# VectorE's attention step reordered: normalisation, residual and norm sums between the two halves of the row maxima

## The chip, the cores and the metric

The kernel runs on one NeuronCore of a Trainium2 chip, as one launch. The metric is device time in microseconds, from launch to end. Five engines work from their own instruction streams and meet only in semaphores: TensorE (PE; its weight loads are shown as PEld), VectorE (DVE), ScalarE (ACT), GpSimd (POOL) and SyncE (SP), which issues every DMA of this kernel.

## The reference, cut to what matters

Four layers follow one another on x, a tensor of 32 x 128 x 128 in fp32 (32 items of 128 tokens, 128 features), conditioned by a 32 x 128 vector. Layer 0 is a graph attention and isn't touched. The other three are transformer layers:

```python
# layer 1: 16 heads, causal; layer 3: 8 heads; each with an MLP of 512 hidden features
xm = layernorm(x) * (1 + scale) + shift
x  = x + gate * (softmax(q @ k.T) @ v @ Wproj + b)
x  = x + gate2 * (gelu(layernorm_mod(x) @ W1 + b1) @ W2 + b2)
# layer 2: 16 heads, and in place of an MLP a second, modulated norm of x
h1 = attention(h) @ Wp.T + bp + hidden
x  = gamma * layernorm(h1) + beta + h1
```

In the kernel's own numbering (`l.n`) the three attentions are 0 ("l1", 16 heads, causal), 1 ("l2", 16 heads, followed by the norm) and 2 ("l3", 8 heads). This text calls them layer 1, layer 2 and layer 3.

## The kernel before

Each attention is a software pipeline over the 32 items, written out by hand for each engine. All engines run the same numbered steps; in step s a stage with lag L works on item s - L, if that lies in 0 to 31. The lags stand in one line each: `S_MT = 1` (row maxima turned), `S_S2 = 3` (scores for the exponentials), `S_PV = 4`, `S_NR = 5` (normalisation), `S_OT = 6` (output turned), `S_Y = 7` (output product and residual), and for layer 2 alone `S_NS = 8` (sums of the norm on DVE), `S_NV = 9` (variance and shift on POOL), `S_NX = 10` (normalised row on ACT), `S_NA = 11` (scale, shift and add on POOL). An engine works through its step in program order. Nothing but semaphores and this order decides when something runs.

**PE, in a step of layers 1 and 2** (`attend_pe`): `score_qk(0)` (two PSUM banks, four heads each, L1799; in layer 1 with mask products, L1772, ahead), `score_kq(0)` (L1826), `turn_max` (L1846), `turn_heads` (L1897), `score_qk(1)`, `score_kq(1)`, `turn_o` (L1857), `out_product` (L1868), `product_v` (32 small products, L1884). The q-k scores of an item fill four banks, of which two exist: `score_qk(1)` waits until DVE has taken the maxima of the first two, and `score_qk(0)` of the next step until it has taken those of the last two. Layer 3 has two banks an item, one for each half of the step; there `turn_o` stands ahead of the second half, and a product waits only for the maxima of the item before. `turn_heads` waits for `copy_heads` of ACT. `out_product` waits for `xadd` of the item before it, because all items share one bank, and for OT, which is a step old.

**DVE** (`attend_dve`): the maxima (`max_bank`, L1429), `split_max` (L1443, L1445), `normalise` (L1453 reciprocal, L1457 multiply; waits for `o4t`, that is for `turn_heads` of this step), `add_x` (L1467, the residual; waits for the output product `yp` and for POOL's `xb`), and in layer 2 `norm_stats` (L1477 to L1480). In steps 33, 35 and 37 `ln_rows` (L1223, L1227, L1237) of the next part follows: sums of one group of four items, and the normalised rows of the group before.

**ACT** (`attend_act`): `copy_heads` (L1107), exponentials 0 (L1077), `copy_max` (L1088), exponentials 1, `copy_o` (L1097), exponentials 2 and 3, and in layer 2 last the normalised row NT of item s - `S_NX` (L1128). NT has two buffers, so L1128 waits for `xn` of the item two before: it can't run until POOL has finished with that buffer.

**POOL** (`attend_pool`): copy of V for a later step (L822), in layers 1 and 3 the gated weights (L831), the bias added to x (L838), in layer 2 variance and shift of item s - `S_NV` (L845 to L853), and for item s - `S_NA` three operations on the full row (L860, L863, L866; the last gives `xn`). L860 waits, for the first item of each group of four, until the row pair NROW of this group has been loaded:

```python
if u % GB == 0:
    pool.wait_ge(nri[u // GB], 16 * (st.div(S_NA, 2 * GB) + 1))
```

**SP** (`attend_loads`), in each step: waits for the turned maxima (`mtc`) and sends them to SBUF rows (two DMAs, L573), then issues three loads of q and k parts for a later group (L508), every fourth step the bias and gate rows, and last in layer 2 the norm rows NROW (L557, 512 KB, two groups in two buffers). The first two groups are loaded in steps 4 and 6, the others in

```python
if l.n == 1 and st.fixed % GB == 0 and GB <= st.fixed - S_NA - 1 < B - GB:
    k = (st.fixed - S_NA - 1) // GB
    sp.wait_ge(xn, GB * k)
    load_norm_rows(k + 1, (k + 1) % 2)
```

With `S_NA = 11` and `GB = 4` these are steps 16, 20, ... 36, for groups 2 to 7. POOL reaches the first item of group 2 in step 8 + 11 = 19, of group 3 in step 23, and so on: three steps after the load is issued.

Of the kernel before, what the change touches and what calls it, by code (L numbers as in the profile page):

```python
# [16 lines left out]
B, S, D = 32, 128, 128  # L17
# [86 lines left out]
def run_steps(eng, step, n, last, first, unroll, rounds, begin=0):  # L104

    for s in range(begin, first):
        step(Step(n, s))
    if rounds:
        with eng.Fori(0, rounds) as i:
            for t in range(unroll):  # L110
                step(Step(n, None, first, unroll, i, t))
    for s in range(first + unroll * rounds, last):
        step(Step(n, s))


def build(nc, x, cond, adj, mats, cols, rows, out, stop="all"):
# [11 lines left out]
    with ExitStack() as ctx:  # L128
# [253 lines left out]
        def head_in_attention(st):  # L382

            return Step(NG, (st.fixed - B) // 2) if st.fixed in (B + 1, B + 3, B + 5) else None
# [39 lines left out]
            return not isinstance(g, int) or g + n < NG  # L424

        G_ROWS, G_TURN, G_MAIN, G_TAIL = 1, 2, 3, 4
        S_MT, S_S2, S_PV, S_NR, S_OT, S_Y = 1, 3, 4, 5, 6, 7

        S_NS, S_NV, S_NX, S_NA = 8, 9, 10, 11


        @block.sync
# [730 lines left out]
        def _(dve):  # L1163
# [229 lines left out]
            for l in LAYERS:  # L1393
                u = LN_OF[l.n]

                def project_dve(st):
                    ln_rows(u, st)
                    if not st.on(G_MAIN):
                        return
                    g, r = st.item(G_MAIN), st.mod(G_MAIN, 2)  # L1400
                    n = NG * l.n + g
                    dve.wait_ge(q1, n + 1)
                    if l.n or st.past(G_MAIN + 1):
                        dve.wait_ge(q3, n)
                    if l.biased:
                        dve.scalar_tensor_tensor(R1[:, 0, :], bank(2 + r), CS[:, 2 + l.n:3 + l.n], Q3[:, r, 0, :],
                                                 ALU.add, ALU.subtract).then_inc(sp1, 1)
                    else:
                        dve.scalar_tensor_tensor(R1[:, 0, :], bank(2 + r), l.q_scale, Q3[:, r, 0, :],
                                                 ALU.mult, ALU.subtract).then_inc(sp1, 1)  # L1410
                    dve.wait_ge(k1, n + 1)
                    if l.n or st.past(G_MAIN + 1):
                        dve.wait_ge(k3, n)
                    dve.scalar_tensor_tensor(R1[:, 1, :], bank(4 + r), c(l.name + "_k") if l.biased else 0.0,
                                             K3[:, r, 2, :], ALU.add, ALU.subtract).then_inc(spk1, 1)

                run_steps(dve, project_dve, NG, NG + G_MAIN, 4, 2, 2, HEAD)
                if stop == "p1":
                    return

                def attend_dve(st):
                    def max_bank(j):
                        if not st.on(0):
                            return
                        b, r = st.item(0), st.mod(0, 2)
                        dve.wait_ge(s1, S2_BASE[l.n] + l.banks * b + j + 1)
                        if j == 0 and st.past(2):
                            dve.wait_ge(ms2, B * l.n + b - 1)
                        dve.tensor_reduce(M[:, r, l.first[j]:l.first[j] + 4],  # L1429
                                          bank(qk_bank(l, st, j)).rearrange("p (h k) -> p h k", h=4),  # L1430
                                          AX.X, ALU.max, negate=True).then_inc(mx, 1)

                    def split_max():

                        if not st.on(0):
                            return
                        b, r = st.item(0), st.mod(0, 2)
                        m = M[:, r, 0:l.heads].rearrange("p (e g) -> p e g", g=8)
                        parts = MB[:, r, 0:2 * l.heads].rearrange("p (e c g) -> p e c g", c=2, g=8)
                        dve.wait_ge(mx, S2_BASE[l.n] + l.banks * (b + 1))  # L1440
                        if st.past(2):
                            dve.wait_ge(mt, B * l.n + b - 1)
                        dve.tensor_copy(parts[:, :, 0, :], m).then_inc(ms1, 1)  # L1443
                        dve.wait_ge(ms1, B * l.n + b + 1)
                        dve.tensor_tensor(parts[:, :, 1, :], m, parts[:, :, 0, :], ALU.subtract).then_inc(ms2, 1)  # L1445

                    def normalise():
                        if not st.on(S_NR):
                            return
                        b, r = st.item(S_NR), st.mod(S_NR, 2)  # L1450
                        o = P[:, 5, 0:32 * l.heads].rearrange("p (h c) -> p h c", c=32)
                        dve.wait_ge(o4t, B * l.n + b + 1)
                        dve.reciprocal(RD[:, r, 0:l.heads].unsqueeze(2), o[:, :, l.dh:l.vw]).then_inc(rd, 1)  # L1453
                        dve.wait_ge(rd, B * l.n + b + 1)
                        if st.past(S_NR + 2):
                            dve.wait_ge(ot, B * l.n + b - 1)
                        dve.tensor_tensor(ON[:, r, :].rearrange("p (h c) -> p h c", c=l.dh), o[:, :, 0:l.dh],  # L1457
                                          RD[:, r, 0:l.heads].unsqueeze(2).to_broadcast([128, l.heads, l.dh]),
                                          ALU.mult).then_inc(nrm, 1)

                    def add_x():
                        if not st.on(S_Y):
                            return
                        b = st.item(S_Y)
                        dve.wait_ge(yp, B * l.n + b + 1)
                        dve.wait_ge(xb, B * l.n + b + 1)
                        dve.tensor_tensor(X[:, b, :], bank(7, 0, D), X[:, b, :], ALU.add).then_inc(xadd, 1)  # L1467

                    def norm_stats():
                        if not st.on(S_NS):  # L1470
                            return
                        b, j = st.item(S_NS), st.mod(S_NS, GB)
                        dve.wait_ge(xadd, B + b + 1)
                        if st.past(S_NS + GB):
                            dve.wait_ge(nve, b - GB + 1)
                            dve.wait_ge(nmn, b - GB + 1)
                        dve.bn_stats(NSTATS[:, j, :], X[:, b, :]).then_inc(nst, 1)  # L1477
                        dve.wait_ge(nst, b + 1)
                        dve.memset(after_stats[:, j % 2:j % 2 + 1], 0.0)
                        dve.bn_aggr(NMV[:, j, :], NSTATS[:, j, :]).then_inc(nag, 1)  # L1480

                    for j in range(l.banks):
                        max_bank(j)
                    split_max()
                    normalise()
                    add_x()
                    if l.n == 1:
                        norm_stats()
                    if head_in_attention(st):
                        ln_rows(u + 1, head_in_attention(st))  # L1490

                if l.n == 1:
                    run_steps(dve, attend_dve, B, B + S_NV, B, 1, 0)
                    continue
                run_steps(dve, attend_dve, B, B + S_Y, 9, 8, 2)
                if stop == l.name + "a":
                    return

                um = LN_OF[l.n] + 1

                def group_tail(st):
                    ln_rows(um, st)
                    if l.n == 0 and head_in_groups(st):
                        ln_rows(um + 1, head_in_groups(st))
                    if st.on(G_TAIL):
                        g, r = st.item(G_TAIL), st.mod(G_TAIL, 2)
                        li = l.n // 2
                        dve.wait_ge(dn, NG * li + g + 1)
                        dve.wait_ge(mgi[r], 32 * (NG // 2 * li + st.div(G_TAIL, 2) + 1))
                        if st.past(G_TAIL + 2):  # L1510
                            dve.wait_ge(xg, NG * li + g - 1)
                        dve.tensor_tensor(GATES[:, 4 + r, :], bank(4 + r), GATES[:, r, :], ALU.mult).then_inc(yg, 1)

                run_steps(dve, group_tail, NG, NG + G_TAIL, 4 if l.n else 6, 2, 2 if l.n else 1, HEAD)
                if stop in (l.name + "m", l.name + "f"):
                    return
# [539 lines left out]
```

## Time and profile before

| | us |
|---|---|
| runs shown, median (lowest, highest) | 952.23 (949.16, 956.19) |
| profiled execution | 952.12 |
| its span, first to last instruction | 950.4 |
| busy: PE, DVE, ACT, POOL | 772.1, 646.3, 524.7, 487.8 |

Times of rows are microseconds from the span's start. The graph layer comes first; the attention of layer 1 runs from 278 (first maxima) to 446, then its MLP; the attention of layer 2 from 550 to 729, with its tail of norms; that of layer 3 from 765 to 881, and the last MLP to the end. In the attentions a step can be told in the trace by its first pair of maxima (L1429).

### The profile page before, as it was taken

The numbers are of one execution on the slowest core, as the hardware profiler recorded it, in microseconds if no ns is written. First come the engines' busy times: TensorE is split into PE (matmuls) and PEld (weight loads), VectorE is DVE, ScalarE is ACT, GpSimd is POOL, SyncE is SP. The second block draws the span as 40 slices with busy tenths as digits, with TensorE's granted clock in tenths as the row PEclk, the third lists the DMA queues.
The fourth block names the chain that finished last, engine by engine and source line by source line (L and its number), as shares of the span: only waits on it lengthen the run. The fifth ranks groups of instructions, "written<-read, shape, count | busy, mean of one in ns | idle before, by whom it ended". The sixth has DMA issues, their size and how long they took to land.

```text
span 950.4 us, 25270 instructions
## 1 busy us (share of the span) xinstructions
PE 772.1 (81%) x8558; PEld 554.0 (58%) x8558; DVE 646.3 (68%) x1770; ACT 524.7 (55%) x1139; POOL 487.8 (51%) x857
## 2 busy tenths in 40 slices
PE   4998888987757999997998748787775848888997
PEld 1566666666435777765775426555553536655675
DVE  4678978878855877775336667888865757776520
ACT  2434444343743666666556646677664746665553
POOL 7556667556850222225347632666679833334443
PEclk9998979788986999999999958999996969999899
DMA  6811111000695466621322984667420985771224
GB/s 145 236 50 50 50 42 45 12 1 8 155 264 102 84 123 111 118 51 46 67 53 62 251 189 105 105 127 138 77 55 34 251 226 125 168 157 46 63 70 116
DMA packets 63129, 99.31 MB, mean 104 GB/s; under 512 B 10202, under 2 KB 44586, under 8 KB 58410
## 3 DMA queue, kind: packets, MB, share of 16 engines
q1 hardware_dynamic: 63018, 97.86, 45.1%
q8 instruction: 67, 1.10, 0.5%
q14 instruction: 44, 0.36, 0.2%
HBM read 75.68 MB, written 21.15 MB: 102 GB/s over the span
## 4 chain that ended last, share of the span: by engine, by line
PE 32%; issue 17%; DVE 15%; DMA 13%; POOL 11%; SPq 6%; ACT 5%; DVEq 0%; POOLq 0%; ACTq 0%
DVE M L1429 7%; DMA TKf<-parts_k_l 6%; PE P L1950 5%; PE P L1942 4%; PE P L1799 4%; PE P L1884 3%; PE P L1772 2%; PE P L1826 2%; DMA TQf<-MT 2%; SPq L508 2%; POOL KBLK L730 2%; PE P L1677 2%; DMA parts_q_l<-Q3f 2%; SPq L492 2%; POOL Q3f L740 2%
## 5 line engine op out<-in xcount | busy, mean ns | idle before, releaser
L1429 DVE TENSOR_REDUCE M<-P 128x4 f32<-128x512 f32 x320 | 208.0, 685 | 84.5 <-PE P L1799 82.4
L1077 ACT ACTIVATE PROB<-P 128x512 f32<-128x512 f32 x320 | 182.3, 594 | 56.5 <-PE P L1826 53.2
L822 POOL COPY HID<-VALL 128x144 f32<-128x144 f32 (+3 forms) x96 | 30.2, 316 | 241.3 <-PE P L1884 241.1
L1799 PE MATMUL P<-TKf,TQf 49*128 49x128 bf16 (+2 forms) x1280 | 81.2, 231 | 34.2 <-DVE M L1429 21.5
L1884 PE MATMUL P<-PROB,HID 128*32 128x128 f32 x2560 | 92.8, 283 | 0.0
L1799 PEld LDWEIGHTS P<-TKf,TQf 49*128 49x128 bf16 (+2 forms) x1280 | 56.0, 101 | 58.0 <-DVE M L1429 29.3
L1826 PE MATMUL P<-TQf,TKf 51*128 51x128 bf16 (+2 forms) x1280 | 78.9, 224 | 11.1 <-DMA TQf<-MT 8.2
L1950 PEld LDWEIGHTS P<-W,HID 128*128 128x128 f32 x512 | 64.6, 191 | 28.7 <-issue 17.1
L1237 DVE TENSOR_SCALAR XH<-X,MV,RSTD 128x128 f32<-128x128 f32 (+1 forms) x160 | 66.6, 478 | 19.2 <-POOL RSTD L711 19.1
L740 POOL TENSOR_TENSOR Q3f<-Q3f,NM 128x640 f32<-128x640 f32 x32 | 40.7, 1272 | 72.5 <-DVE NM L1324 72.5
L1151 ACT ACTIVATE HID<-P,C 128x512 f32<-128x512 f32 x64 | 44.0, 687 | 59.6 <-PE P L1942 59.6
L1097 ACT ACTIVATE OT<-P 128x128 f32<-128x128 f32 x96 | 26.7, 278 | 86.2 <-PE P L1857 85.9
L1884 PEld LDWEIGHTS P<-PROB,HID 128*32 128x32 f32 x2560 | 66.1, 112 | 12.3 <-issue 1.0
L928 ACT ACTIVATE XM<-P,V 128x128 f32<-128x128 f32 x160 | 64.2, 454 | 8.9 <-PE P L1554 8.9
L1950 PE MATMUL P<-W,HID 128*128 128x128 f32 x512 | 68.9, 281 | 0.1
L986 ACT ACTIVATE HID<-Q3f 128x640 f32<-128x640 f32 x32 | 23.6, 737 | 77.5 <-POOL Q3f L740 77.5
L1826 PEld LDWEIGHTS P<-TQf,TKf 51*128 51x128 bf16 (+2 forms) x1280 | 56.2, 98 | 17.1 <-DMA TQf<-MT 9.5
L1897 PE MATMUL P<-ident,YG 128*128 128x128 f32 x320 | 57.0, 294 | 10.1 <-ACT YG L1107 8.9
L1942 PE MATMUL P<-XM,W 128*128 128x512 f32 x128 | 63.9, 602 | 0.0
L1677 PEld LDWEIGHTS P<-VB,PROB 120*128 120x128 f32 (+1 forms) x384 | 50.2, 207 | 17.7 <-issue 10.5
L1107 ACT ACTIVATE YG<-P 128x512 f32<-128x512 f32 (+1 forms) x96 | 50.8, 529 | 13.5 <-PE P L1884 13.1
L1677 PE MATMUL P<-VB,PROB 120*128 120x54 f32 (+1 forms) x384 | 51.6, 289 | 6.7 <-DVE R L1335 6.7
(208 smaller groups left out, 1822.5 us busy)
## 6 DMA issues: line engine op xcount, KB each, us to landing
PROB<-gate_rows SPq DMA_DIRECT2D x32, 256.0 KB, 4.3
parts_q_l<-Q3f SPq DMA_DIRECT2D x32, 192.0 KB, 3.7
parts_k_l<-K3f SPq DMA_DIRECT2D x32, 192.0 KB, 3.7
TQf<-parts_q_l SPq DMA_DIRECT2D x32, 192.0 KB
TKf<-parts_k_l SPq DMA_DIRECT2D x32, 192.0 KB
XM<-gate_rows SPq DMA_DIRECT2D x24, 256.0 KB, 5.3
TQf<-parts_q_l SPq DMA_DIRECT2D x40, 128.0 KB
TKf<-parts_k_l SPq DMA_DIRECT2D x40, 128.0 KB
```

What stands on the lines that cost most here:

```text
L740: pool.tensor_tensor(t, t, NM0[:, j % 2, :].unsqueeze(2).to_broadcast([128, 32, NGT]), ALU.add).then_inc(t0s, 1)
L928: act.activation(XM[:, r, S * j:S * j + S], bank(r, S * j, S * j + S), ACT.Identity, bias=V[:, VI["c" + LN[u][0]], bass.ds(b, 1)], scale=V ...
L1077: act.activation(PROB[:, r, l.first[j]:l.first[j] + 4, :].rearrange("p h q -> p (h q)"), bank(2 + j % 2), ACT.Exp).then_inc(ex, 1)
L1237: dve.tensor_scalar(XH[:, r, j, :], X[:, GB * g + j, :], MV[:, r, j, 0:1], RSTD[:, r, j:j + 1], ALU.subtract, ALU.mult).then_inc(xh, 1)
L1429: dve.tensor_reduce(M[:, r, l.first[j]:l.first[j] + 4], bank(qk_bank(l, st, j)).rearrange("p (h k) -> p h k", h=4), AX.X, ALU.max, negate= ...
L1677: last = pe.matmul(bank(2, 9 * h0, 9 * (h0 + n)), WT[0:k, j % 2, i, :], VB[0:k, j, h0:h0 + n, :].rearrange("p k c -> p (k c)"), start=True ...
L1799: last = pe.matmul(bank(qk_bank(l, st, j), 128 * i, 128 * i + 128), TQ[lo:lo + l.extra, r, h % 8, tok], TK[lo:lo + l.extra, r, h % 8, tok] ...
L1826: last = pe.matmul(bank(2 + j % 2, 128 * i, 128 * i + 128), TK[lo:lo + l.extra + 2, r, h % 8, tok], TQ[lo:lo + l.extra + 2, r, h % 8, tok] ...
L1884: last = pe.matmul(P[lo:lo + 32, 4, 128 * i:128 * i + 128], VS[:, r, h, :], PROB[:, r, h, :], start=True, stop=True, tile_position=(0, lo))
L1897: last = pe.transpose(bank(5, 128 * i, 128 * i + 128), O4[:, 128 * i:128 * i + 128], ident[:, :])
L1942: pe.matmul(bank(2 + k % 2), w(f"{l.name}_up{k}"), XM[:, r, :], start=True, stop=True).then_inc(up, 1)
L1950: last = pe.matmul(bank(4 + r, S * j, S * j + S), HID[:, r, k, S * j:S * j + S], w(f"{l.name}_down{k}"), start=(k == 0 and j == 0), stop=( ...
```

## The change

In `attend_dve` the order within a step becomes: first half of the maxima, `normalise`, `add_x`, in layer 2 `norm_stats`, second half of the maxima, `split_max`. The residual gets a lag of its own, `S_AX = 8`, one more than that of the output product, and the four lags of layer 2's norm go up by one each, to 9, 10, 11 and 12. DVE's loops end one step later. The code of the other engines isn't edited, but what they compute from `S_NS` to `S_NA` moves with these numbers: in the steps of POOL, ACT and SP too.

```diff
-        S_MT, S_S2, S_PV, S_NR, S_OT, S_Y = 1, 3, 4, 5, 6, 7
-        S_NS, S_NV, S_NX, S_NA = 8, 9, 10, 11
+        S_MT, S_S2, S_PV, S_NR, S_OT, S_Y, S_AX = 1, 3, 4, 5, 6, 7, 8
+        S_NS, S_NV, S_NX, S_NA = 9, 10, 11, 12
...
                     def add_x():
-                        if not st.on(S_Y):
+                        if not st.on(S_AX):
                             return
-                        b = st.item(S_Y)
+                        b = st.item(S_AX)
                         dve.wait_ge(yp, B * l.n + b + 1)
...
-                    for j in range(l.banks):
+                    for j in range(l.banks // 2):
                         max_bank(j)
-                    split_max()
                     normalise()
                     add_x()
                     if l.n == 1:
                         norm_stats()
+                    for j in range(l.banks // 2, l.banks):
+                        max_bank(j)
+                    split_max()
                     if head_in_attention(st):
                         ln_rows(u + 1, head_in_attention(st))
...
-                run_steps(dve, attend_dve, B, B + S_Y, 9, 8, 2)
+                run_steps(dve, attend_dve, B, B + S_AX, 9, 8, 2)
```

## Rows read from the trace of the kernel before

**Rows 1.** The page, costliest groups: busy, mean ns, idle time before and its releaser

```profile
L1429 DVE TENSOR_REDUCE M<-P 128x4 f32<-128x512 f32 x320 | 208.0, 685 | 84.5 <-PE P L1799 82.4
```

**Rows 2.** The timeline, a step of layer 1: start, duration, engine, line [idle before]

```profile
342.10 0.25 DVE L1453 RECIPROCAL RD<-P 128x16 f32<-128x16 f32 x1
...
342.59 0.28 DVE L1467 TENSOR_TENSOR X<-P,X 128x128 f32 x1
...
343.46 0.66 PE L1897 MATMUL P<-ident,YG 128*128 128x128 f32 x4
...
344.96 1.29 DVE L1429 TENSOR_REDUCE M<-P 128x4 f32<-128x512 f32 x2 [0.71 <-PE P L1799]
...
345.30 0.36 PEld L1868 LDWEIGHTS P<-WG,OT 128*128 128x128 f32 x2
...
346.79 0.09 PEld L1772 LDWEIGHTS P<-future,ident_b 64*128 64x128 bf16 x1 [0.20 <-issue]
```

**Rows 3.** The timeline, a step of layer 2

```profile
623.72 0.50 ACT L1128 ACTIVATE KF<-X,NSHIFT,NRSTD 128x128 f32<-128x128 f32 x1
623.72 0.40 PE L1799 MATMUL P<-TKf,TQf 48*128 48x128 bf16 x8
623.73 0.25 DVE L1453 RECIPROCAL RD<-P 128x16 f32<-128x16 f32 x1
...
624.84 1.27 DVE L1429 TENSOR_REDUCE M<-P 128x4 f32<-128x512 f32 x2
...
626.16 0.40 PE L1799 MATMUL P<-TKf,TQf 48*128 48x128 bf16 x8 [0.74 <-DVE M L1429]
...
628.21 0.40 PE L1799 MATMUL P<-TKf,TQf 48*128 48x128 bf16 x8
```

**Rows 4.** The chain of waits in layer 2: start, duration, what

```profile
588.90 1.28 DVE M L1429 x2
...
690.01 1.28 DVE M L1429 x2
```

**Rows 5.** The timeline, step 20 of layer 2, SP and ACT

```profile
641.34 0.39 SPq L557 DMA_DIRECT2D HID<-gate_rows  x1
...
641.69 0.50 ACT L1128 ACTIVATE KF<-X,NSHIFT,NRSTD 128x128 f32<-128x128 f32 x1
```

**Rows 6.** L557, issue to landing of its eight loads

```profile
DMA to landing us min/median/max: 4.9/5.5/8.1
```

**Rows 7.** The timeline, the end of layer 2 from step 32 on: SP, POOL, ACT

```profile
696.30 10.93 SPq L557 DMA_DIRECT2D HID<-gate_rows  x2
...
697.56 0.32 POOL L822 COPY HID<-VALL 128x144 f32<-128x144 f32 x1
...
702.23 0.20 POOL L709 TENSOR_TENSOR VE<-MV,eps 128x4 f32<-128x4 f32 x1 [1.34 <-DVE MV L1227]
...
721.11 0.19 POOL L845 TENSOR_TENSOR NVE<-NMV,eps 128x1 f32<-128x1 f32 x1
...
722.23 0.45 POOL L860 TENSOR_TENSOR KF<-KF,HID 128x128 f32<-128x128 f32 x1
...
723.29 0.45 POOL L866 TENSOR_TENSOR X<-X,KF 128x128 f32<-128x128 f32 x1
...
726.43 0.49 ACT L1128 ACTIVATE KF<-X,NSHIFT,NRSTD 128x128 f32<-128x128 f32 x1 [2.10 <-POOL X L866]
```

**Rows 8.** The timeline, the end of layer 1, from step 35

```profile
439.45 0.39 PE L1868 MATMUL P<-WG,OT 128*128 128x128 f32 x2
...
440.05 0.28 DVE L1467 TENSOR_TENSOR X<-P,X 128x128 f32<-128x128 f32 x1
...
446.68 0.63 PE L1554 MATMUL P<-ident,XH 128*128 128x128 f32 x4 [1.84 <-DVE XH L1237]
```

**Rows 9.** The timeline, a step of layer 3

```profile
825.21 0.41 PE L1897 MATMUL P<-ident,YG 128*128 128x128 f32 x2
...
826.47 0.30 PEld L1868 LDWEIGHTS P<-WG,OT 128*128 128x128 f32 x2
```

## The prediction

> **What bounds the kernel now.** I read the page first, then the timeline of one undisturbed step of each attention, then the chain of waits, then DMA landings. The page makes DVE's maxima look like a wait on TensorE [rows 1]; whether moving work around them pays depends on which side of a half step is late. Call the start of PE's `score_qk(0)` T.
>
> In layer 1 PE starts its step with "issue", not with a wait for DVE: its own products filled the second half step [rows 2]. Before the second pair of maxima DVE sat idle 0.71 us for scores. In layer 2 it is otherwise: at T DVE turned to the reciprocal, and through residual and norm sums reached the first maxima 1.11 us later (623.73 to 624.84), though the scores were there after 0.40 us; PE then waited 0.74 us at `score_qk(1)` [rows 3]. So the first half of a layer 2 step is bound by exactly the work that the change moves, and the step takes 4.49 us (623.72 to 628.21). Between the maxima of steps 9 and 31 lie 101.1 us for 22 steps [rows 4]; 22 x 4.49 is 98.8, the other 2.3 us are waits for late keys.
>
> **The moved work, layer 1.** The first maxima end at 344.25 (344.96 less the idle 0.71), and the heads are turned by 344.12, so `normalise` starts at once. Reciprocal to end of residual is 0.77 us (342.10 to 342.87): it ends about 345.05, and the next maxima wanted to start at 344.96. The 0.1 us is covered: those maxima now end at 346.35, while PE starts its next step only at 346.79. `out_product` now waits for a residual of the same step, 345.05 plus a semaphore, and stood at 345.30. Cost 0, cover 0.2 to 0.4 us; without it, 0.1 us a step [rows 2].
>
> **Layer 2.** New loop: scores 0.40 and semaphore 0.05, maxima 1.27, normalisation to norm sums 1.11, maxima 1.27 again, semaphores 0.1: 4.2 us instead of 4.49 [rows 3]. DVE becomes the bound, because the moved work now delays the second maxima and uses up their slack. Gain 0.3 us a step, over 22 steps 6.6 us. Against it, late keys: a step that starts on DVE's path has no 0.74 us of cover for them, and each load gets 0.6 us less in two steps. Bounds: all 2.3 us vanish, or 2.6 us more; I take +1.0.
>
> **Layer 3.** The heads are turned at 825.62; plus 0.77 and two semaphores of 0.05 the residual is there at 826.49, and `out_product` stood at 826.47 [rows 9]. That is 0 to 0.1 us late on about 27 steps, 0 to 2.7 us; I take 1.0, as the row is nearer to zero. No wait on maxima shortens here.
>
> **The lags of the norm: SP's load of the norm rows.** The condition is `st.fixed % 4 == 0 and 4 <= st.fixed - S_NA - 1 < 28`. With `S_NA = 12`, step 16 gives 3 and drops out; group 2 is loaded in step 20 (7), groups 3 to 7 in steps 24 to 40. But POOL reaches the first item of group 2 (item 8) in step 8 + 12 = 20. The load came three steps ahead of its use and now comes in the same step. Behind `mtc`, the maxima rows and three key loads it is issued 0.35 us before the next step begins (L557 at 641.34; ACT's L1128, which falls on the step's start as in rows 3, at 641.69) [rows 3, 5], so at T + 4.1. It lands 4.9 to 8.1 us later, median 5.5 [rows 6]. POOL stands at L860 until T + 9.6, and its three operations take 1.5 us (722.23 to 723.74) [rows 7]: `xn` comes at T + 11.1.
>
> Queued behind the waiting POOL are the next V copy and bias, both with a step to spare. Who waits is ACT: L1128 of the next step needs the NT buffer that POOL holds. It may start at the latest when the step after begins, T + 8.4, or `copy_heads`, `turn_heads` and with it PE and DVE are late. So the step is late by 11.1 - 8.4 = 2.7 us: landing less 2.8 us. This happens in steps 20, 24 and 28: 3 x 2.7 = 8.1 us; between 3 x 2.1 and 3 x 5.3 at the extreme landings. POOL need not have caught up by the next such step: there it waits for a load again.
>
> The Trainium skill, "DMA: Bandwidth & Descriptors", Anatomy of one DMA, prices a transfer at 2.0 us plus bytes over 436 GB/s; for 512 KB that is an estimate of 3.2 us, by which the three stalls would cost 1.2 us and the sum come to about 955. The rows are all above it, and the sum goes by the rows.
>
> **The end of layer 2.** From step 32 on POOL is the path: ACT's last L1128 waits for POOL [rows 7], and the projections of layer 3 wait for ACT. The load of step 32 is issued at 696.3 and lands at 701.8, POOL is through at 703.3, where it began step 33 at 697.56: 5.8 us late. The 1.34 us that it idled at 702.23 absorb some. And one item more is then open than before, 2.6 us (721.11 to 723.74): 5.8 - 1.3 + 2.6 = 7.1 us [rows 7]. The loads of steps 36 and 40 wait for nothing that is late: free.
>
> **The ends of layers 1 and 3.** From step 35 on there are no maxima; `out_product` ran at 439.45, ahead of DVE's work in that step, and now waits for the residual at 440.05 + 0.28, 0.9 us more, and so in the next steps; in step 37 a residual stands behind `ln_rows`. Of this PE had 1.84 us of cover before the first turned rows of the MLP; by my walk through the order 1.0 us comes out [rows 8]. Bounds 0 and 3; layer 3, same order, more cover: 0.2.
>
> **Sum:** -6.6 + 1.0 + 8.1 + 7.1 + 1.0 + 1.0 + 0.2 = +11.8 us. The profiled execution took 952.12 us (span 950.4), 0.1 under the median of 952.23, so the sum stands against the median as well: 964 us, +1.2%. About 1% (9.5 us) is what a measurement here can tell from no change.
>
> **The rivals.**
> - *Quick landings:* every one at 4.9 us, and the keys relieved by the pauses: -6.6 - 2.3 + 6.3 + 6.5 + 1.2 (ends and layer 3 at half) = +5.1, and with SP at L557 1 us sooner 3.0 and 1.0 less: 953 to 957 us. For it: one of eight landings did take 4.9, and by the end the queue is empty. Against: the median, and that SP has its three key loads ahead of L557 each time [rows 6]. The page's 3.2 us would come out here too.
> - *POOL's wait harms nobody, and the reordering wins:* ACT had slack, and the late item is made up. The place is L1128 after steps 20, 24, 28, the price 0.3 us a step; it decides once landing plus 1.5 us ends before T + 8.4, that is below 2.8 us. Then -6.6, late keys gone too (-2.3), the end's extra item 2.6 hidden or not: 943 to 948 us. Against: the shortest landing is 4.9 us [rows 6], and POOL's work on an item, 2.6 us [rows 7], brings it to L860 long before.
> - *Worse still:* landings as the longest row, 8.1, keys fully exposed: 3 x 5.3, 2.6, 9.7 at the end, 2.7 and 3: about +27, 979 us.
> - *The change doesn't do what it says:* it could leave DVE's order without effect, if the first maxima weren't late for DVE. In layers 1 and 3 that is so; in layer 2 the 0.74 us speaks against it. The stalls would then stand alone: 8.1 + 7.1 + 2.2, 970 us, inside the range.
>
> **Numbers.** Forecast with its spread 75%, quick landings 15%, harmless wait 10%. The forecast lies only 2.3 us above the bound of "same" (952.2 + 9.5 = 961.7), and 0.6 us less landing in the four waits would bring it there; I give that a fifth of it. Slower by over 1%: 0.60; within 1%: 0.15 + 0.15 + 0.06 = 0.36; faster 0.04. Range 952 to 975: it leaves out the harmless wait and the worst landings.
>
> **What would show it.** In layer 2 the first maxima start 0.45 us after T, no reciprocal ahead of them; undisturbed steps of 4.2 us in steps 9 to 19; from step 22 on every fourth step 2 to 4 us longer; L860 released by a DMA in steps 20, 24, 28 and 32; the distance from the last maxima of layer 2 to the last L866 up by 7 us; in layer 1 steps of 4.49 us as before. Wrong would be: no DMA as releaser of L860, or ACT's L1128 without a wait in steps 21, 25, 29; or layer 2 steps still at 4.49, if `out_product` or the exponentials, not DVE, close the new loop.

## The result

The changed kernel takes 976.07 us (median of four runs, 969.17 to 984.3) against 951.84 for the kernel before beside it: a ratio of 1.023, 95% interval 1.018 to 1.028. Executions over 1.5% above the fastest of their kernel are left out of the ratios (here the one of 984.3; the median of the other three is 974.77) and of the comparisons of stretches below, in which the traces of two kernels are missing for it, those with early rows in the new order everywhere, without and with early keys. The forecast was 964.

The profiled execution took 969.17 us (span 967.1), 17.05 more than the profiled one of before (952.12). It is the fastest of the four, so its trace accounts for some 17 of the 22 us that the ratio stands for; the rest isn't placed. Cut at the first maxima of steps, the two traces differ like this (us; the sizes in the last column are the prediction's). Here and below a step's length is the time from the first maxima of the step before it to its own:

```
stretch                                   before   after   differs  forecast
start to first maxima                      277.8   276.9     -0.9     0
layer 1, steps 0 to 31                     144.1   144.1      0.0     0
end of layer 1 to first maxima of 2        128.4   128.8     +0.4    +1.0
layer 2, steps 0 to 9                       38.7    36.2     -2.5    not in the sum
layer 2, steps 9 to 31                     101.1   109.1     +8.0    +2.5 (-6.6 +1.0 +8.1)
end of layer 2 to first maxima of 3         74.9    80.9     +6.0    +7.1
layer 3, steps 0 to 31                      99.2   101.8     +2.6    +1.0
step 31 of layer 3 to the end               86.4    89.3     +2.9    +0.2
```

**An undisturbed step of layer 2.** The timeline of the changed kernel, step 14 (start, duration, engine, line, idle before it and its releaser; TensorE's lines are two higher than before):

```profile
605.89 0.40 PE L1801 MATMUL P<-TKf,TQf 48*128 48x128 bf16 x8
...
606.12 0.39 PE L1828 MATMUL P<-TQf,TKf 50*128 50x128 bf16 x8
606.32 1.29 DVE L1429 TENSOR_REDUCE M<-P 128x4 f32<-128x512 f32 x2
...
607.52 0.25 DVE L1453 RECIPROCAL RD<-P 128x16 f32<-128x16 f32 x1
607.66 0.40 PE L1801 MATMUL P<-TKf,TQf 48*128 48x128 bf16 x8 [0.31 <-DVE M L1429]
...
608.63 1.25 DVE L1429 TENSOR_REDUCE M<-P 128x4 f32<-128x512 f32 x2
...
609.94 0.40 PE L1801 MATMUL P<-TKf,TQf 48*128 48x128 bf16 x8
...
610.37 1.29 DVE L1429 TENSOR_REDUCE M<-P 128x4 f32<-128x512 f32 x2
```

The first maxima of a step now start 0.43 us after TensorE's first scores (605.89 to 606.32), the reciprocal follows them, and TensorE's wait at `score_qk(1)` is 0.31 us where it was 0.74 [rows 3]. From maxima to maxima the step takes 4.05 us (606.32 to 610.37) instead of 4.49.

**A stall.** The timeline from step 20 on, the step in which SP asks for norm rows and POOL first needs them:

```profile
636.64 0.39 SPq L557 DMA_DIRECT2D HID<-gate_rows  x1
...
640.74 0.40 PE L1801 MATMUL P<-TKf,TQf 48*128 48x128 bf16 x8
641.17 1.29 DVE L1429 TENSOR_REDUCE M<-P 128x4 f32<-128x512 f32 x2
...
644.99 0.46 POOL L860 TENSOR_TENSOR KF<-KF,HID 128x128 f32<-128x128 f32 x1 [11.83 <-DMA HID<-gate_rows]
646.06 0.45 POOL L866 TENSOR_TENSOR X<-X,KF 128x128 f32<-128x128 f32 x1
646.61 0.49 ACT L1128 ACTIVATE KF<-X,NSHIFT,NRSTD 128x128 f32<-128x128 f32 x1 [5.97 <-POOL X L866]
647.64 1.12 PE L1899 MATMUL P<-ident,YG 128*128 128x128 f32 x4 [6.12 <-ACT YG L1107]
648.68 0.61 PE L1801 MATMUL P<-TKf,TQf 48*128 48x128 bf16 x8
```

The chain is the forecast one: load, L860, L866, ACT's L1128, `copy_heads`, `turn_heads`. Two things are larger. The load takes 8.3 us (636.64 to 644.99), a little over the slowest of before, 8.1 [rows 6]. And behind the stall TensorE is slow: L1899 takes 1.12 us instead of 0.66, L1801 0.61 instead of 0.40. The table by stretches shows the granted clock there (stretch, its length, busy time of PE, PEld, DVE, ACT, POOL with instructions, granted TensorE clock, DMA share, GB/s):

```profile
636.00:646.00 10.00, 5.12 (x113) 3.59 (x105) 6.10 (x18) 3.82 (x10) 0.91 (x2) 1.00 0.77 135
646.00:651.00 5.00, 3.36 (x35) 2.58 (x39) 2.13 (x8) 2.92 (x8) 4.64 (x15) 0.53 0.11 21
651.00:661.00 10.00, 9.09 (x176) 6.64 (x170) 8.14 (x26) 7.47 (x19) 6.42 (x20) 0.89 0.64 112
```

TensorE stood for 6.12 us up to 647.64 and is granted 0.53 of its clock over the second stretch, so mostly the lower of its two levels, 1.2 GHz. The three long steps are 23, 27 and 31, with 11.82, 10.26 and 6.79 us: 7.8, 6.2 and 2.7 over the 4.06 of an undisturbed one. The whole of it in the list of waits (engine, tile and line, what it waited for: us, times, longest):

```profile
POOL KF L860 <- DMA HID<-gate_rows: 33.0, 4, 11.8
```

And the page's row for the maxima (busy, mean ns, idle before it):

```profile
L1429 DVE TENSOR_REDUCE M<-P 128x4 f32<-128x512 f32 x320 | 207.7, 684 | 71.6 <-PE P L1801 70.1
```

DVE now waits 71.6 us ahead of its maxima instead of 84.5 [rows 1], and yet the kernel is slower: the idle time that the page shows for a line doesn't tell whether it is on the path.

### The profile page after: what moved, and what is told of

It reads as the page before. It is cut to its first block, busy times and chain, and to the rows that moved or that the text cites. A ratio compares the mean times of both kernels' runs of the same rounds, so it can differ in the third digit from the quotient of the medians.

```text
span 967.1 us, 25274 instructions
## 1 busy us (share of the span) xinstructions
PE 784.9 (81%) x8558; PEld 561.3 (58%) x8558; DVE 649.7 (67%) x1770; ACT 526.9 (54%) x1139; POOL 486.0 (50%) x857
## 4 chain that ended last, share of the span: by engine, by line
PE 35%; DMA 16%; issue 15%; POOL 13%; DVE 9%; SPq 6%; ACT 5%; DVEq 0%; POOLq 0%; ACTq 0%
DMA TKf<-parts_k_l 7%; PE P L1952 5%; PE P L1886 5%; PE P L1944 4%; DVE M L1429 4%; PE P L1801 4%; PE P L1828 3%; DMA HID<-gate_rows 3%; PE P L1774 3%; DMA parts_q_l<-Q3f 2%; SPq L508 2%; SPq L573 2%; DMA TQf<-MT 2%; PE P L1679 2%; POOL KBLK L730 2%
## 5 line engine op out<-in xcount | busy, mean ns | idle before, releaser
L1429 DVE TENSOR_REDUCE M<-P 128x4 f32<-128x512 f32 x320 | 207.7, 684 | 71.6 <-PE P L1801 70.1
L1801 PE MATMUL P<-TKf,TQf 49*128 49x128 bf16 (+2 forms) x1280 | 82.9, 234 | 22.4 <-DVE M L1429 11.8
L1886 PE MATMUL P<-PROB,HID 128*32 128x128 f32 x2560 | 96.6, 291 | 0.0
L1801 PEld LDWEIGHTS P<-TKf,TQf 49*128 49x128 bf16 (+2 forms) x1280 | 57.3, 103 | 47.8 <-DVE M L1429 22.9
L1886 PEld LDWEIGHTS P<-PROB,HID 128*32 128x32 f32 x2560 | 68.4, 115 | 13.2 <-issue 2.1
L1899 PE MATMUL P<-ident,YG 128*128 128x128 f32 x320 | 58.9, 301 | 20.0 <-ACT YG L1107 19.7
L1514 DVE TENSOR_TENSOR PROB<-P,PROB 128x512 f32<-128x512 f32 x16 | 11.1, 691 | 67.1 <-PE P L1952 67.1
```

The costliest lines, as they stand in the source:

```text
L1429: dve.tensor_reduce(M[:, r, l.first[j]:l.first[j] + 4], bank(qk_bank(l, st, j)).rearrange("p (h k) -> p h k", h=4), AX.X, ALU.max, negate= ...
L1801: last = pe.matmul(bank(qk_bank(l, st, j), 128 * i, 128 * i + 128), TQ[lo:lo + l.extra, r, h % 8, tok], TK[lo:lo + l.extra, r, h % 8, tok] ...
L1886: last = pe.matmul(P[lo:lo + 32, 4, 128 * i:128 * i + 128], VS[:, r, h, :], PROB[:, r, h, :], start=True, stop=True, tile_position=(0, lo))
L1899: last = pe.transpose(bank(5, 128 * i, 128 * i + 128), O4[:, 128 * i:128 * i + 128], ident[:, :])
```

## The experiments

Ratios are against the kernel before on the same chip, with the 95% interval. Runs of one kernel spread by 10 us or more here, so the ratios carry the verdicts and the traces the mechanism.

### Is it the late load?

The changed kernel with SP's condition following the lag (rows loaded four steps ahead of use):

```diff
-if l.n == 1 and st.fixed % GB == 0 and GB <= st.fixed - S_NA - 1 < B - GB:
-    k = (st.fixed - S_NA - 1) // GB
+if l.n == 1 and st.fixed % GB == 0 and GB <= st.fixed - S_NA < B - GB:
+    k = (st.fixed - S_NA) // GB
```

> The changed kernel with SP's condition following the new lag: the norm rows of group k+1 are loaded in steps 16, 20, ... 36 again, four steps ahead of their use. Theory (the late load carries the loss, the new order itself gains): no wait of POOL for a DMA, steps of layer 2 at 4.06 us throughout, the TensorE clock after step 23 back at the old level; -0.9 before layer 1, -2.4 and -2.3 in steps 0 to 20, -4.7 in steps 20 to 31, +1 to +3 at the end of layer 2, +2 to +5 in layer 3: 943 to 949 us, faster than the kernel before by 0.3 to 1%. Rival (the longer lag and the order cost by themselves, in layers 1 and 3 and at the ends): the long steps 23, 27, 31 go, but the time stays at 955 to 965 us.

Measured 1.004 (1.001 to 1.007). POOL waits for no DMA at L860 any more, and 1.9% of the 2.3 are gone, some 18 us. What is left is a loss of 0.4% where the theory had a gain of 0.3 to 1%: the rival's result. Where the gain went is taken up below.

The other way round, the kernel before with only the load made late:

```diff
-if l.n == 1 and st.fixed % GB == 0 and GB <= st.fixed - S_NA - 1 < B - GB:
-    k = (st.fixed - S_NA - 1) // GB
+if l.n == 1 and (st.fixed + 1) % GB == 0 and 2 * GB <= st.fixed - S_NA < B:
+    k = (st.fixed - S_NA) // GB - 1
```

> The kernel before, DVE's order and lags untouched, with the norm rows of group k+1 loaded in the very step in which POOL first needs them (steps 19, 23, ... instead of 16, 20, ...). Theory (the late load is the cause, whatever the order): the last L866 of a group comes at landing + 1.5 us, ACT's slack with 4.49 us steps is 0.6 us more than in the changed kernel, so steps 22, 26, 30 are longer by 4 to 7 us, with a lower TensorE clock behind them, the end of layer 2 later by 4 to 6 us: +15 to +22 us, 967 to 974. Rival (the late load hurts only together with the faster steps or the new lags): under +5 us.

Measured 1.0125 (1.009 to 1.016): +12 us, short of the 15 to 22 expected, far from the rival's 5. Its timeline in layer 2 (the profiled execution was the slowest of its six, 973.29 us against a median of 966.15, so its sizes stand at the upper end):

```profile
641.40 0.39 SPq L557 DMA_DIRECT2D HID<-gate_rows  x1
...
650.81 0.45 POOL L860 TENSOR_TENSOR KF<-KF,HID 128x128 f32<-128x128 f32 x1 [11.18 <-DMA HID<-gate_rows]
652.41 0.49 ACT L1128 ACTIVATE KF<-X,NSHIFT,NRSTD 128x128 f32<-128x128 f32 x1 [6.12 <-POOL X L866]
...
656.29 1.94 PE L1884 MATMUL P<-PROB,HID 128*32 128x128 f32 x32
```

The same chain and the same slow TensorE behind it (L1884 1.08 us undisturbed) without any new order. Steps 22, 26 and 30 are 7.0, 4.3 and 0.5 us over 4.49, for loads of 9.4, 6.9 and 5.5 us. So the late load costs 12 us by itself, where taking it away from the changed kernel gave 18. That the shorter step of the new order makes up the difference is likely, but not shown.

One step ahead instead of none:

```diff
+if l.n == 1 and (st.fixed + 1) % GB == 0 and 2 * GB <= st.fixed + 1 - S_NA < B:
+    k = (st.fixed + 1 - S_NA) // GB - 1
```

> The changed kernel with the norm rows loaded one step before their use (steps 19, 23, ... instead of 20, 24, ...), all else as changed. By the prediction's formula a stall is landing - 2.8 us; one step more of 4.06 us makes it landing - 6.9, so only landings over 6.9 us would lengthen a step. Theory: POOL still waits at L860 for the DMA by 1 to 5 us, but steps 22, 26, 30 show no long step, and the time is that of the version with the rows four steps ahead, +0 to +0.6% against before. Rival (any wait of POOL is passed on, because POOL has no slack of its own): stalls of 2 us or more remain, +1% or more.

Measured 1.012 (1.007 to 1.017): between the two, and the rival's size, not the theory's. POOL's waits fell to 15.7 us in four. The longest, 6.79 us, fell on steps 20 and 21, which were long already (5.53 and 5.29), and made no other long. The second, behind a load that took 8.7 us, still reached TensorE:

```profile
655.29 0.46 POOL L860 TENSOR_TENSOR KF<-KF,HID 128x128 f32<-128x128 f32 x1 [5.74 <-DMA HID<-gate_rows]
656.90 0.49 ACT L1128 ACTIVATE KF<-X,NSHIFT,NRSTD 128x128 f32<-128x128 f32 x1 [1.96 <-POOL X L866]
657.93 1.00 PE L1899 MATMUL P<-ident,YG 128*128 128x128 f32 x4 [1.47 <-ACT YG L1107]
```

A wait of 1.5 us of TensorE made step 27 7.01 us long, 2.9 over its 4.06: twice the wait itself. The profiled execution of this kernel is its fastest, 949.45 us, and the median 957.47; whether more such waits came in the others isn't shown.

### What does the clock add?

The changed kernel with filler work ahead of `turn_heads`, in the waits:

```diff
+if l.n == 1 and st.fixed in (22, 26, 30):
+    pe.wait_ge(nrm, B * l.n + b)
+    for i in range({22: 32, 26: 24, 30: 12}[st.fixed]):
+        pe.transpose(bank(5, 128 * (i % 4), 128 * (i % 4) + 128), ident[:, :], ident[:, :])
```

> The changed kernel, late loads included, with 32, 24 and 12 extra 128x128 transposes on TensorE (results unused) just ahead of the turn of the heads in steps 22, 26 and 30 of layer 2, where it stands idle for the stalled ACT. They add 5.3, 4.0 and 2.0 us of work inside waits of about 6, 4 and 3 us. Theory (part of each stall's price is the TensorE clock at half level after the idle stretch): L1899 and L1801 behind the stall take 0.66 and 0.40 us instead of 1.12 and 0.61, and 2 us per long stall come back: 3 to 6 us faster than the changed kernel, 970 to 973. Rival (the clock falls for another reason, or follows the work done): no gain, or a loss of up to 3 us where the fillers outlast the wait: 975 to 980.

Measured 1.016 (1.012 to 1.019), against 1.023 (1.018 to 1.028) without them: with 68 useless transposes the kernel is some 0.7% faster, though the two intervals just touch. The two long stalls of its trace, L1898 being the filler:

```profile
642.00 3.71 PE L1898 MATMUL P<-ident 128*128 128x128 f32 x32
645.55 0.60 PE L1904 MATMUL P<-ident,YG 128*128 128x128 f32 x4
...
647.50 1.08 PE L1886 MATMUL P<-PROB,HID 128*32 128x128 f32 x32
...
662.31 2.84 PE L1898 MATMUL P<-ident 128*128 128x128 f32 x24
668.49 1.11 PE L1904 MATMUL P<-ident,YG 128*128 128x128 f32 x4 [3.34 <-ACT YG L1107]
...
671.33 1.94 PE L1886 MATMUL P<-PROB,HID 128*32 128x128 f32 x32
```

The first stall is filled to its end, and what follows runs at the upper level (L1886 1.08). The second load came later, the filler ran out, TensorE stood 3.34 us, and what follows runs at half speed (1.94). One trace holds both outcomes. The stall's size agrees too: the first load took 6.3 us, the prediction's formula gives 6.3 - 2.8 = 3.5, and step 23 was 3.3 over its 4.06; the second, 7.9 - 2.8 = 5.1, was 7.8 over. The difference, 2.7, is what the lower clock cost there. (The filler does not account for the whole 0.7%, since its first load was also 2 us quicker than in the changed kernel's trace.)

### Why the residual comes a step later

```diff
-S_MT, S_S2, S_PV, S_NR, S_OT, S_Y, S_AX = 1, 3, 4, 5, 6, 7, 8
-S_NS, S_NV, S_NX, S_NA = 9, 10, 11, 12
+S_MT, S_S2, S_PV, S_NR, S_OT, S_Y, S_AX = 1, 3, 4, 5, 6, 7, 7
+S_NS, S_NV, S_NX, S_NA = 8, 9, 10, 11
```

> The changed order of DVE (normalisation, residual and norm sums between the halves of the maxima), but the residual in its old step (lags 8 to 11 and the loads as before): DVE then takes in the middle of a step the output product that PE makes in the same step. Theory (the one-step lag is what makes the order affordable): DVE stands at the residual until out_product, 0.7 to 1 us after it could go, and the second maxima with it; steps of layer 1 go from 4.49 to about 4.9, of layer 2 to 4.6 to 5.0, layer 3 up too: 970 to 995 us. Rival (PE shifts out_product for free, the lag is needless): layer 2 at 4.1 us a step, 940 to 948 us in all.

Measured 1.037 (1.033 to 1.041), within the 970 to 995 us expected. Steps are 5.25 us in layer 1 and 4.86 to 5.5 in layer 2, and the timeline of layer 1 shows why:

```profile
353.58 0.29 DVE L1457 TENSOR_TENSOR ON<-P,RD 128x128 f32<-128x128 f32 x1
...
354.58 0.39 PE L1870 MATMUL P<-WG,OT 128*128 128x128 f32 x2
355.12 0.29 DVE L1467 TENSOR_TENSOR X<-P,X 128x128 f32 x1 [1.24 <-PE P L1870]
355.32 1.28 DVE L1429 TENSOR_REDUCE M<-P 128x4 f32<-128x512 f32 x2
```

DVE stands 1.24 us in the middle of the step for a product that TensorE makes only behind the second scores of the same step, and the second maxima stand behind it. The lag is what makes the order possible; it is not a detail of it. In layer 2 TensorE waits 0.97 us for DVE in about every second step of this kernel, and behind most of these waits the small products ran at the lower clock (1.94 us instead of 1.08; granted clock of steps 9 to 31 0.86), so part of the 3.7% is the clock.

### Where did the gain of layer 2 go?

New order and lag in layer 2 alone, rows early:

```diff
+lag = S_AX if l.n == 1 else S_Y           # add_x
+first = l.banks // 2 if l.n == 1 else l.banks   # maxima ahead of normalise()
```

> DVE's new order and the residual's longer lag in layer 2 alone, layers 1 and 3 exactly as before, norm rows loaded four steps ahead. Theory (layers 1 and 3 pay 1 to 4 us at their ends for a reordering that gives them nothing): 1 to 4 us under the kernel with the new order everywhere and early norm rows (956), 952 to 955 us; layer 2 as there, steps of 4.06 us with late keys at 12, 20, 28. Rival (layers 1 and 3 cost nothing): 955 to 957.

Measured 1.003 (0.999 to 1.007; one execution of 3632 us left out). Undisturbed steps are 4.06 us, which is 22 x 0.43 = 9.5 us gained between steps 9 and 31; but the stretch took 99.0 us instead of 101.1, 9.7 over 22 x 4.06. Most of that, some 8.5, lies in steps 12 (4.71), 20 (6.22), 21 (5.87), 28 (6.35) and 29 (5.70). The timeline at step 20:

```profile
633.00 0.40 PE L1806 MATMUL P<-TKf,TQf 48*128 48x128 bf16 x8 [2.19 <-DMA TKf<-parts_k_l]
...
636.79 1.94 PE L1891 MATMUL P<-PROB,HID 128*32 128x128 f32 x32
...
638.66 0.61 PE L1806 MATMUL P<-TKf,TQf 48*128 48x128 bf16 x8
```

The waits for keys between 585 and 690 us (us, times, longest):

```profile
PEld P L1806 <- DMA TKf<-parts_k_l: 6.9, 5, 2.6
```

The keys come 2.2 us late, TensorE idles, falls to the lower level, and the next step pays again. The kernel before had 4.5 us in five such waits in this stretch, but its excess over 22 x 4.49 is only 2.3 us: the rest lay in the slack of its longer steps.

So earlier keys. In layers 1 and 2, four loads in each of three steps instead of three in each of four, in the new order and, as the control, in the old one:

```diff
-load_rows(g, r, st.mod(-1, GB))
+q = st.mod(-1, GB)
+if l.halves == 1 or q < 3: load_rows(g, r, q)
+if l.halves == 2 and q < 3: load_rows(g, r, 3, (q,))     # one block of the last quarter
```

> The changed kernel with the norm rows four steps ahead again and, in layers 1 and 2, the last twelfth-loads of each group of queries and keys issued a step earlier (four in each of three steps instead of three in each of four; layer 3 as it is). The kernel with early norm rows alone had steps of 4.06 us in layer 2 but lost 11.7 us to late keys in steps 12, 16, 20, 24, 28, with the TensorE clock at half level behind the longest. Theory (the faster loop has run into the key loads, and they took the gain): those steps shrink to 4.1 to 4.6 us, 9 to 10 us less in layer 2 and 2 to 3 in layer 1, against 956: 942 to 948 us. Rival (the queue as a whole is behind, not the moment of issue; or the fourth load of a step makes SP late for the maxima rows): no gain, 953 to 960.

> The kernel before with the same earlier loads of queries and keys, nothing else changed. It has 2.3 us of late keys in layer 2 and about 3 us in layer 1. Theory (late keys cost the old order little, the new one much): 3 to 5 us less than before, 947 to 949 us, and the new order with the same loads is then the faster of the two by 3 us or more. Rival (the loads are the real lever in either order and the new order is worth nothing): both come out at the same time.

Measured: new order 0.999 (0.996 to 1.003), old order **0.992** (0.989 to 0.995). The keys were a lever, but of 0.5% in the new order (1.004 to 0.999), where 8 to 14 us were expected, and of 0.8% in the old one. So the theory's second half fell: the new order with the same loads is the slower one. In layer 1 both now have steps of 4.49 from the tenth on, but for step 17 (4.57 and 4.74). In layer 2 of the new order the long steps moved to 20 (7.14) and 25 (6.41), with another DMA behind them:

```profile
631.81 0.40 PE L1832 MATMUL P<-TQf,TKf 50*128 50x128 bf16 x8 [1.90 <-DMA TQf<-MT]
...
634.90 1.83 PE L1890 MATMUL P<-PROB,HID 128*32 128x128 f32 x32
```

TensorE waits for the maxima rows, two loads of 4 KB issued from 626.89 on. Ahead of them on SP's queue were 512 KB of norm rows (622.15) and four loads of queries and keys. So the last attempt spreads the broadcasts in layer 2: norm rows in two loads two steps apart, bias rows one step later. With it, three kernels: the new order everywhere, the old order, and the new order in layer 2 alone.

> The changed kernel with early norm rows, keys a step earlier, and in layer 2 the broadcast loads spread over the steps: norm rows as two loads of 256 KB, two steps apart, and the bias rows one step later. With early keys alone its long steps were 20 (7.14 us) and 25 (6.41 us), where TensorE waited 1.90 us for the 4 KB of maxima rows, issued behind 512 KB of norm rows and five key loads. Theory (the DMA queue's backlog is what takes the faster loop's gain): no step of layer 2 above 4.6 us after step 9, 22 steps in 90 to 92 us instead of 96 to 103, 5 to 8 us under the version with early keys: 940 to 944 where before stands at 949. Rival (the queue is full on average, or other DMAs take their place): long steps of 5 to 7 us remain, no gain.

> The kernel before with the same three changes of the loads (early keys, norm rows in halves, bias rows later), old order and lags. The old order with early keys alone was 0.8% faster than before. Theory (slack of the old loop already hides the rest): the same as that, 0.8% to 1.1% under before, steps of 4.49 us throughout; the new order with the same loads then gains 22 x 0.43 = 9 us in layer 2 and loses 2 to 4 us at the ends, 5 us under this one. Rival (the new order never pays, as its ends and the clock take it all back): both the same, or this one faster.

> New order and lag in layer 2 alone, layers 1 and 3 in the old order, with all the loads as in the spread version. Layers 1 and 3 alone in the new order measured +0.6% against before. Theory (that price is real and lies at the ends of the two layers): 3 to 6 us under the version with the new order everywhere, the fastest of all, 1.3 to 1.8% under before. Rival (the 0.6% was mostly a lower TensorE clock by chance): within 1 us of it.

Measured 1.004 (1.000 to 1.008), 1.002 (0.998 to 1.006) and 0.996 (0.992 to 1.000); expected were some 0.991 to 0.995, 0.989 to 0.992 and 0.982 to 0.987. The 22 steps took 97.1, 99.4 and 98.3 us in the three traces; the forecast of 90 to 92 failed. In the first, TensorE's waits for data shrank to at most 0.8 us, but TensorE twice stood in the middle of a step, once for the exponentials (1.30 us) and once for nothing that the profile shows:

```profile
646.10 1.70 PE L1893 MATMUL P<-PROB,HID 128*32 128x128 f32 x25 [2.27 <-issue]
647.73 0.34 PEld L1808 LDWEIGHTS P<-TKf,TQf 48*128 48x128 bf16 x8 [0.38 <-issue]
```

In the third the maxima rows were late again (five waits, 5.9 us). And in the old order the spreading brought a late load of its own: the second half of the norm rows is asked for in step 18 and needed in step 19, and POOL waited for it three times, the longest:

```profile
668.22 0.45 POOL L867 TENSOR_TENSOR KF<-KF,HID 128x128 f32<-128x128 f32 x1 [2.77 <-DMA HID<-gate_rows]
```

So whether spreading is of use is left open; the old order's 0.992 with early keys alone is the best measured here. What the three do show is that with the same loads layer 2 alone (0.996) beats the new order everywhere (1.004).

### The ends of the layers

The new order in layers 1 and 3 alone, layer 2 as before:

```diff
+lag = S_Y if l.n == 1 else S_AX           # add_x
+first = l.banks if l.n == 1 else l.banks // 2
```

> The new order and lag in layers 1 and 3 alone, layer 2 exactly as before. The prediction priced this at +2.2 us (1.0 at the end of layer 1, 1.0 in the steps of layer 3, 0.2 at its end). Theory: 0 to +3 us, 952 to 955, steps of 4.49 and 3.08 us unchanged, the cost at the ends of the two layers. Rival (the longer lag costs more in layer 3, whose steps are short, as the changed kernel's +5.5 us from its first step on suggests): +4 us or more.

Measured 1.006 (1.002 to 1.010), near +6 us, where the prediction had +2.2: the rival's size. One part is steady in all traces. From the first maxima of step 31 to the end of the kernel, the five traces with the new order in layer 3 and the lag of 8 take 89.3 to 90.1 us, the six with the old order 86.3 to 87.5: in the mean +2.7. The timeline of the changed kernel there:

```profile
885.26 0.46 PE L1870 MATMUL P<-WG,OT 128*128 128x128 f32 x2 [0.58 <-DVE X L1467]
...
888.15 0.46 PE L1870 MATMUL P<-WG,OT 128*128 128x128 f32 x2 [0.58 <-DVE X L1467]
...
891.03 0.46 PE L1870 MATMUL P<-WG,OT 128*128 128x128 f32 x2 [0.80 <-DVE X L1467]
```

`out_product` waits for the residual of its own step, and the last steps are 2.9 us apart. In the kernel before the same rows stand 2.0 us apart, without a wait:

```profile
872.37 0.44 PE L1868 MATMUL P<-WG,OT 128*128 128x128 f32 x2
...
874.36 0.46 PE L1868 MATMUL P<-WG,OT 128*128 128x128 f32 x2
```

Three steps at 0.9 us are the 2.7. From step 31 of layer 1 to the first maxima of layer 2 the same comparison is looser: 128.2 to 131.4 us against 128.3 to 129.9, in the mean +1.2. The same traces differ by 2.2 us more in the mean between steps 0 and 31 of layer 3 (101.0 to 103.8 against 98.6 to 102.8), which makes up the 6. There TensorE waits for keys and then has the lower clock, as here in the kernel with layers 1 and 3 alone:

```profile
811.04 0.40 PE L1806 MATMUL P<-TKf,TQf 96*128 96x128 bf16 x4 [0.77 <-DMA TKf<-parts_k_l]
...
813.55 1.06 PE L1891 MATMUL P<-PROB,HID 128*32 128x128 f32 x16
814.53 0.61 PE L1806 MATMUL P<-TKf,TQf 96*128 96x128 bf16 x4
```

Its step 18, wholly at a granted clock of 0.50, took 4.74 us instead of 3.08. All five traces with the new order have one to four steps of 3.9 us or more past the sixth, and so have two of the six with the old one (the one with layer 2 alone: steps 28 to 30, 4.01, 4.24 and 4.53). The ranges overlap, so that the new order brings these steps on is not shown.

## Why the prediction was right, and where it was not

The direction and the cause were right. The size was not: the ratio stands for +22 us where +11.8 was forecast, and the time lies at the very end of the range of 952 to 975, with 974.77 just inside it and the median of all four runs, 976.07, just outside. In the profiled pair the sum is off by only 5 us, and part of that is luck: stalls 8.6 us too small, the end of layer 3 2.7 and its steps 1.6, against steps of layer 2 that gained 5.4 more than forecast and four small terms, 2.8 together. Step by step:

- **Steps of layer 2.** Forecast 4.2 us, measured 4.06: DVE's work between the maxima took 1.02 us, not 1.11 (607.61 to 608.63), and from the second maxima's end to the next first ones it was 0.49, not 0.55. The gain over 22 steps is 9.5 us, not 6.6. Steps 0 to 9 gained 2.5 us more, which the sum left out (in the mean over the traces here the new order gains 1.4 there).
- **Steps of layer 1.** As forecast: 4.49 us, and 144.1 us from step 0 to 31 in both traces.
- **Late keys.** In the changed kernel itself the term is small: 2.4 us in steps 16 and 20, against 2.3 before, inside its bounds of -2.3 and +2.6. That was luck: probably the stalls give the later loads time. With the stalls out of the way the term fails: it is some +7 (9.7 us in the trace with layer 2 alone against 2.3 before). The bounds counted the lost cover, 0.74 us a step, and 0.6 us less for each load. They left out that a wait of TensorE can be paid for again at the lower clock.
- **The stalls.** Place, chain and number as forecast: L1128 behind L860 after steps 20, 24 and 28. The formula landing less 2.8 gives, for the loads of 8.3, 6.9 and 5.4 us, 5.5, 4.1 and 2.6; measured were 7.8, 6.2 and 2.7, so only the third fits. The sum of 8.1 was short by 8.6 us, half because the median landing of 5.5 stood for loads of which two came later, half because TensorE's clock after a wait was not in the formula. The Trainium skill, "DMA: Bandwidth & Descriptors", Anatomy of one DMA, by which the load would be an estimate of 3.2 us, is further off than any of them; its fit is of transfers issued on the GpSimd path, and these are SP's. The least that L557 took in this trace is 4.9, as before.
- **The end of layer 2.** Forecast +7.1, measured +6.0. POOL waits 5.87 us at L860 for the load of step 32 (5.8 forecast) and ACT for POOL behind it. The extra item costs less than 2.6: with the rows asked for at least a step ahead, the stretch is 75.2 to 76.3 us in four traces against 74.9.
- **The end of layer 1.** Forecast +1.0, measured +0.4 in this pair, +1.2 in the mean of the traces, and L1870 does wait for the residual (1.50 us at 446.72).
- **Layer 3.** The steady steps are 3.08 us as before, so the 0 to 0.1 us a step that gave +1.0 did not come. The +2.6 measured lie in single steps instead (28 and 29: 4.35 and 4.52 us, against 3.71 and 3.33 before), behind a wait for keys of 1.2 us. The end of layer 3, +0.2, was the wrong term: what the prediction walked through for layer 1 costs 2.7 us here. It assumed more cover there and did not read a row for it.
- **The rivals.** Quick landings, the harmless wait and the change without effect are out. "Worse still", 979 us, comes nearest to the median, but not by its reasons: one landing of three was over 8 us, not all, and the lower clock isn't in its sum.

## What to carry to other kernels

When a lag changes, look for every load whose issue is worked out from it by a condition, and compare the step of issue with the step of use; here three steps of lead went down to none through one `- 1` in a condition, and that was 1.9 of the 2.3%. A loop that gets shorter is a loop that reaches its loads sooner: look at the waits for DMAs that are short now, and price what they become. And try in the old order, on its own, what you change to rescue the new one: here earlier keys gave 0.8% in the old order, and no version with the reordering was faster than that.

## What the runs showed of the hardware

**A wait of TensorE can be paid twice.** After standing 6 us for ACT, 2.2 us for keys or 1.5 us for heads, it worked on at the lower of its two clock levels for much or most of the next step: L1886 1.94 us instead of 1.08, L1899 1.12 instead of 0.66, L1801 0.61 instead of 0.40; the granted clock of the 5 us behind the first stall was 0.53. With transposes in the wait it stayed at the upper level. Beside the wait itself that cost 1.5 to 2.7 us in the cases above. Not every wait costs that: the third stall of the changed kernel, with a wait of 1.9 us, came to 0.1 over the formula. And one of 1.48 us for keys was not followed by the lower clock at all: the products behind it kept their 1.08 us, and the granted clock from 631 to 637 was 1.00:

```profile
632.63 0.40 PE L1801 MATMUL P<-TKf,TQf 48*128 48x128 bf16 x8 [1.48 <-DMA TKf<-parts_k_l]
...
635.57 1.08 PE L1886 MATMUL P<-PROB,HID 128*32 128x128 f32 x32
```

The Trainium skill, "TensorE: Matmul & The Clock Gate", HAM oscillation, tells of a kernel whose matmuls start at the lower clock behind every wait for a DMA; here the wait of 2.2 us for keys agrees with it, the waits for ACT show the same, and the one of 1.48 us does not.

**A small DMA behind large ones.** 4 KB of maxima rows, issued at 626.89 us behind 512 KB of norm rows and the key loads, held TensorE's scores until 631.81; the norm rows themselves landed at 630.75. So its size alone did not say when it would arrive. That what was ahead of it held it up fits the times, but is not shown by a run of its own. The Trainium skill, "DMA: Bandwidth & Descriptors", Queues, rings and completion order, says that each engine consumes a ring's descriptors in order; the row agrees with that, but no run here took the broadcasts off SP's queue to show it.
